# Attention with three score banks, maxima turned by DMA and weight sums inverted by DMA

## What was changed

All of it is in the attention function. A third score bank takes the bank that the spread sums and the turned maxima used, and in the last step and a half the sweep's banks join. TensorE's list in a tile becomes two scores, a part of the sweep, two scores, the mix of the tile before. The maxima, negated by VectorE, are written transposed to DRAM by a DMA of single elements and read back as rows; GpSimd cuts them into pieces. The sums' inverses go to DRAM and come back broadcast to the rows they scale, and GpSimd multiplies, where TensorE spread them and VectorE multiplied. Values are copied once per head group instead of once per step. SyncE's list has another order, and all loops are written out.

```diff
+    RING = 3
+    ROOMY = (STEPS - 1) * TURN - LEAD * HG
...
-        ps_score = [ps(f"ps_score{k}", [P, CW]) for k in range(2)]
+        ps_score = [ps(f"ps_score{k}", [P, CW]) for k in range(RING)]
         ps_sweep = [ps(f"ps_sweep{k}", [P, 2, CW]) for k in range(2)]
         ps_out = ps("ps_out", [P, CW])
-        ps_misc = ps("ps_misc", [P, CW])
...
+        spare = [ps_sweep[k][:, a, :] for k in range(2) for a in range(2)]
+        banks = [t[:] for t in ps_score] + spare
+        ring = [(ROOMY + n) % RING for n in range(RING)] + list(range(RING, RING + len(spare)))
...
+        def turn_max(sp, i):
+            sp.wait_ge(max_ready, i + 1)
+            sp.dma_start(g.max_rows[:].rearrange("k p -> p k"), neg_max[:], allow_slow_non_contiguous=True).then_inc(max_out, 16)
+            sp.wait_ge(max_out, 16 * (i + 1))
+            if i > 0:
+                sp.wait_ge(cut, 4 * i)
+            sp.dma_start(neg_rows_f[:], g.max_rows[:]).then_inc(max_in, 16)
+        def invert_sums(sp, i):
+            sp.wait_ge(out_copied, i + 1)
             for h in range(HG):
                 sp.dma_start(sums[32 * h:32 * (h + 1), :], mixed[32 * h + D:32 * h + D + 1, :]).then_inc(sums_in, 16)
-            hold(sp, inv_ready, m + 1)
-            hold(sp, spread, m)
+            sp.wait_ge(inv_ready, i + 1)
+            sp.dma_start(g.inv_flat[:].rearrange("(p c) -> p c", c=CW // 32), inv[:]).then_inc(inv_out, 16)
+            sp.wait_ge(inv_out, 16 * (i + 1))
+            if i > 0:
+                sp.wait_ge(normed, i)
             for h in range(HG):
-                sp.dma_start(inv_rows[32 * h + D:32 * h + D + 1, :], inv[32 * h:32 * (h + 1), :]).then_inc(inv_back, 16)
+                sp.dma_start(inv_rows[32 * h:32 * h + D, :],
+                             g.inv_flat[h * CW:(h + 1) * CW].rearrange("(a n) -> a n", a=1).to_broadcast([D, CW])
+                             ).then_inc(inv_back, 16)
...
-                def turn(i):
-                    hold(sp, scored, (i - 3) * TURN)
-                    load_q(sp, i)
-                    invert_sums(sp, i - 4)
-                with sp.Fori(1, NG - 1) as gg:
-                    for r in range(QC):
-                        turn(gg * QC + r)
-                    load_k(sp, gg + 1)
-                with sp.Fori(STEPS - QC, STEPS) as i:
-                    turn(i)
-                with sp.Fori(STEPS - QC, STEPS - 1) as i:
-                    invert_sums(sp, i)
+                turn_max(sp, 0)
+                for i in range(STEPS):
+                    if i > 0:
+                        if i + 3 < STEPS:
+                            sp.wait_ge(scored, i * TURN)
+                            load_q(sp, i + 3)
+                        if i % QC == 0 and i // QC + 1 < NG:
+                            load_k(sp, i // QC + 1)
+                        invert_sums(sp, i - 1)
+                    if i + 1 < STEPS:
+                        turn_max(sp, i + 1)
...
+                def cut_max(i):
+                    pool.wait_ge(max_in, 16 * (i + 1))
+                    if i > 0:
+                        pool.wait_ge(m_in, 16 * MR * i)
+                    pool.tensor_copy(neg_parts[:, 0, :], neg_rows_f[:]).then_inc(cut, 1)
+                    pool.wait_ge(cut, 4 * i + 1)
+                    pool.tensor_tensor(neg_rest[:], neg_rows_f[:], neg_parts[:, 0, :], ALU.subtract).then_inc(cut, 1)
+                    pool.wait_ge(cut, 4 * i + 2)
+                    pool.tensor_copy(neg_parts[:, 1, :], neg_rest[:]).then_inc(cut, 1)
+                    pool.wait_ge(cut, 4 * i + 3)
+                    pool.tensor_tensor(neg_parts[:, 2, :], neg_rest[:], neg_parts[:, 1, :], ALU.subtract).then_inc(cut, 1)
+                    pool.wait_ge(cut, 4 * i + 4)
                     for part in range(MR):
                         pool.dma_start(q6[MAX_ROW + part:MAX_ROW + part + 1, ds(i % 4, 1), :, :].rearrange("r a h n -> r (a h n)"),
                                        neg_parts[:, part, :]).then_inc(m_in, 16)
...
+                def normalise(i):
+                    pool.wait_ge(inv_back, 64 * (i + 1))
+                    pool.tensor_tensor(g.mixed[:, i // QC, (i % QC) * CW:(i % QC + 1) * CW], mixed[:], inv_rows[:],
+                                       ALU.mult).then_inc(normed, 1)
...
+                for i in range(STEPS - 1):
                     for kt in range(KT):
-                        pool.wait_ge(prob_slots, 2 + i * KT + kt + 1)
-                        copy_v(i + 1, kt)
-                        if kt == 11:
-                            neg_rows(i + 1)
+                        if (i + 1) % QC == 0:
+                            pool.wait_ge(mixes, i * KT + kt + 1)
+                            copy_v(i + 1, kt)
+                        if kt == 8 and i > 0:
+                            normalise(i - 1)
+                        if kt == 12:
+                            cut_max(i + 1)
+                normalise(STEPS - 2)
...
                 def score(i, kt, h):
                     u = i * TURN + kt * HG + h
-                    if not roomy(i, kt):
-                        pe.wait_ge(score_slots, u + 1)
-                    elif roomy(i, kt - 1):
-                        pe.wait_ge(score_slots, u - 1)
-                    elif h < 2:
-                        pe.wait_ge(score_slots, u + 1)
+                    if before[u] is not None:
+                        pe.wait_ge(exped, before[u] + 1)
                     else:
-                        pe.wait_ge(sweep_slots, 2 + STEPS * SWEEP)
-                    nc.tensor.matmul(score_bank(i, kt, h),
-                                     k6[0:KR, (i // QC) % 2, h, kt * P:(kt + 1) * P], q6[0:KR, i % 4, h, :],
-                                     start=True, stop=True).then_inc(scored, 1)
+                        if u >= RING:
+                            pe.wait_ge(reduced, STEPS * SWEEP)
+                    nc.tensor.matmul(banks[score_bank(u)], k6[0:KR, (i // QC) % 2, h, kt * P:(kt + 1) * P],
+                                     q6[0:KR, i % 4, h, :], start=True, stop=True).then_inc(scored, 1)
                 def sweep(i, kt):
                     h0, t, quarters = sweep_part(kt)
                     for n, c in enumerate(quarters):
-                        pe.wait_ge(sweep_slots, i * SWEEP + 2 * kt + n + 1)
+                        s = i * SWEEP + 2 * kt + n
+                        if s >= 2:
+                            pe.wait_ge(reduced, s - 1)
...
-                    pe.wait_ge(score_slots, 2 + i * TURN + (kt + 1) * HG)
-                    pe.wait_ge(v_ready, i * KT + kt + 1)
-                    if kt == 0:
+                    pe.wait_ge(exped, i * TURN + (kt + 1) * HG)
+                    pe.wait_ge(v_ready, (i // QC) * KT + kt + 1)
+                    if kt == 0 and i > 0:
                         pe.wait_ge(out_copied, i)
                     for h in range(HG):
                         ins = nc.tensor.matmul(ps_out[32 * h:32 * (h + 1), :], vcur[:, kt, h, :], probs[:, kt % 2, h, :],
                                                start=(kt == 0), stop=(kt == KT - 1))
-                    ins.then_inc(prob_slots, 1)
-                def turn_max(i):
-                    pe.wait_ge(max_ready, i + 1)
-                    nc.tensor.transpose(ps_misc[0:KT, 0:P], row_max[:], g.ident[:]).then_inc(max_turned, 1)
-                def spread_sums(i):
-                    pe.wait_ge(inv_back, 64 * (i + 1))
-                    nc.tensor.matmul(ps_misc[:], g.spread[:], inv_rows[:], start=True, stop=True).then_inc(spread, 1)
-                def turn(i, first=False, ahead=2):
-                    pe.wait_ge(m_in, (i + 1) * 48)
+                    ins.then_inc(mixes, 1)
+                def turn(i):
+                    pe.wait_ge(m_in, 16 * MR * (i + 1))
                     for kt in range(KT):
-                        early = 4 if roomy(i, kt) else 2
-                        for h in range(early):
+                        for h in range(2):
+                            score(i, kt, h)
+                        if kt < LEAD:
+                            if i + 1 < STEPS:
+                                sweep(i + 1, kt + LEAD)
+                        elif i + 2 < STEPS:
+                            if kt == LEAD:
+                                pe.wait_ge(q_in, (i + 3) * 16 * LOADS)
+                                pe.wait_ge(k_in, ((i + 2) // QC + 1) * 16 * LOADS)
+                            sweep(i + 2, kt - LEAD)
+                        for h in range(2, HG):
                             score(i, kt, h)
                         if kt > 0:
                             mix(i, kt - 1)
-                        elif not first:
...
+                        elif i > 0:
                             mix(i - 1, KT - 1)
-                        for h in range(early, HG):
-                            score(i, kt, h)
-                        if kt < KT - LEAD:
-                            if ahead >= 1:
```

(219 more changed lines are left out.)

## The computation

```python
scale = W ** (-0.5)
q, k, v = jnp.split(x @ w_qkv, 3, axis=2)
q = q.reshape(B, S, H, D)
k = k.reshape(B, S, H, D)
attn_score = jnp.einsum('binh,bjnh->bijn', q, k) * scale
attn_weight = jax.nn.softmax(attn_score, axis=2)
out = jnp.einsum('bijn,bjnh->binh', attn_weight, k)
out = out.reshape(B, S, W)
return out @ w_out
```

## Baseline

| what | measured |
|---|---|
| median of three timed runs | 1884.45 us (1881.32 to 1926.33) |
| the profiled execution | 1883.42 us, span 1881.7 us |
| busy in the span: TensorE, VectorE, ScalarE, GpSimd | 90%, 70%, 59%, 21% |
| stretch from 300 to 1250 us: TensorE, VectorE, ScalarE busy | 917.67, 796.46, 705.35 us |
| granted TensorE clock in that stretch | 1.00 |
| median from issue to landing of one of the 12 key loads of a head group | 5.6 us |
| two successive steps' query loads start at | 953.84 and 1000.77 us |

### One profiled run, no edit

The page is one execution under the profiler, slowest core; times in us unless marked ns, Lnnn a source line. Parts: engine busy times, 40 slices in busy tenths (PEclk is TensorE's granted clock), DMA queues, the critical chain, the costliest instruction groups (busy, mean ns, idle before and its releaser), DMA issues. The chain is left out here.

```text
span 1881.7 us, 34976 instructions
## 1 busy us (share of the span) xinstructions
PE 1685.5 (90%) x9772; PEld 722.2 (38%) x9773; DVE 1316.4 (70%) x2262; ACT 1117.9 (59%) x2031; POOL 398.7 (21%) x798
## 2 busy tenths in 40 slices
PE   6895899999999999999999999999865899999992
PEld 2340122222222222222222222222854889999992
DVE  4659888888888888888888888870458456444462
ACT  2240577777777777777777777778318434444440
POOL 7301011111111111111111111110000445555561
PEclk9695899999999999999999999999868999999996
DMA  4165000020002000200020000000350222222225
GB/s 136 57 161 118 17 10 10 10 44 10 10 10 43 10 10 10 43 10 10 10 43 10 10 10 10 1 2 1 110 165 16 36 31 38 38 39 36 36 37 147
DMA packets 77767, 72.96 MB, mean 39 GB/s; under 512 B 21970, under 2 KB 70402, under 8 KB 77682
## 3 DMA queue, kind: packets, MB, share of 16 engines
q1 hardware_dynamic: 60210, 54.35, 11.7%
q0 software_dynamic: 17472, 17.42, 5.7%
HBM read 44.99 MB, written 26.05 MB: 38 GB/s over the span
## 5 line engine op out<-in xcount | busy, mean ns | idle before, releaser
L708 DVE TENSOR_REDUCE part_max<-ps_sweep 128x2 f32<-128x1024 f32 x768 | 902.2, 1220 | 164.4 <-PE ps_sweep L587 161.6
L681 ACT ACTIVATE probs<-ps_score 128x512 f32<-128x512 f32 x1488 | 806.6, 595 | 274.7 <-PE ps_score L577 269.4
L577 PE MATMUL ps_score<-q_pieces,k_pieces 112*128 112x512 bf16 x1488 | 508.2, 387 | 30.4 <-ACT probs L681 1.6
L600 PE MATMUL ps_out<-probs,v_group 128*32 128x512 f32 x3072 | 409.5, 605 | 4.9 <-ACT mixed L673 4.4
L577 PEld LDWEIGHTS ps_score<-q_pieces,k_pieces 112*128 112x128 bf16 x1488 | 112.9, 96 | 593.5 <-ACT probs L681 573.2
L587 PE MATMUL ps_sweep<-k_pieces,q_pieces 48*128 48x512 bf16 x1536 | 248.9, 396 | 32.1 <-DVE part_max L708 28.4
L544 POOL COPY v_group<-v_all 128x64 f32 (+1 forms) x384 | 88.5, 237 | 881.0 <-PE ps_out L600 881.0
L1430 ACT ACTIVATE mixed_all<-ps_h 128x768 f32 (+1 forms) x71 | 57.6, 811 | 214.0 <-PE ps_h L1339 210.8
L1338 PE MATMUL ps_h<-e_x_t_a,mixed_all 128*128 128x128 f32 x852 | 168.1, 279 | 2.8 <-DVE e_x_t_b L1451 2.0
L1347 PE MATMUL ps_y<-w_all,mixed_all 128*128 x852 | 155.4, 332 | 13.9 <-issue 12.2
L1339 PE MATMUL ps_h<-e_x_t_b,mixed_all 65*128 65x128 f32 x852 | 167.1, 277 | 0.0
(11 more groups left out here) (262 smaller groups left out, 1264.5 us busy)
## 6 DMA issues: line engine op xcount, KB each, us to landing
qk_parts<-qk_parts_sb SPq DMA_DIRECT2D x24, 384.0 KB, 3.0
k_pieces<-qk_parts SPq DMA_DIRECT2D x72, 128.0 KB, 5.6
q_pieces<-qk_parts SPq DMA_DIRECT2D x288, 32.0 KB, 1.8
w_all<-in_w_dram SPq DMA_DIRECT2D x8, 576.0 KB, 8.2
expert_sums<-zero_rows SPq DMA_DIRECT2D x1, 3072.0 KB, 11.2
x_rows<-x SPq DMA_DIRECT2D x8, 384.0 KB, 2.6
w_a<-in_w_dram SPq DMA_DIRECT2D x8, 384.0 KB
f_sums<-expert_sums SPq DMA_DIRECT2D x8, 384.0 KB, 7.3
```

What stands on the lines that cost most here:

```text
L577: nc.tensor.matmul(score_bank(i, kt, h), k6[0:KR, (i // QC) % 2, h, kt * P:(kt + 1) * P], q6[0:KR, i % 4, h, :], start=True, stop=True).th ...
L600: ins = nc.tensor.matmul(ps_out[32 * h:32 * (h + 1), :], vcur[:, kt, h, :], probs[:, kt % 2, h, :], start=(kt == 0), stop=(kt == KT - 1))
L681: nc.scalar.activation(probs[:, kt % 2, h, :], score_bank(i, kt, h), ACT.Exp, scale=SCALE).then_inc(score_slots, 1)
L708: nc.vector.tensor_reduce(part_max[:, h0:h0 + 2, t, c], ps_sweep[n][:], AX.X, ALU.max).then_inc(sweep_slots, 1)
```

## Expected

It took TensorE's own work, about 2.55 us a key tile, as the bound once the ring of waits was gone. About 124 us less on steps and 40 back on key loads led to 1,805 us, between 1,755 and 1,875.

## On the chip

The kernel now needs 2.8% less time.

The changed kernel takes 1838.62 us (median; 1817.78 to 1873.0), the kernel before in the same comparison 1884.42 us. The ratio is 0.9723, with an interval from 0.9677 to 0.977: faster by 2.8%, where 1,805 us was predicted. The profiled execution took 1835.93 us.

What follows compares the result with a forecast made beforehand.

Steps and rivals of the forecast that it cites:

- The third bank and the new order let scores run ahead: Steady key tile: scores and mix no longer wait in a ring on the exponentials; 2.88 us falls to 2.58.
- What remains is TensorE's own work: Steady key tile: mix, two score pairs and sweep, about 2.55 us, VectorE's 2.36 close below; 2.58 taken.
- the 124 taken for 22: Attention steps: each falls from 46.9 us to about 41.3, so 22 steps give back about 124 us.
- 40 us back: Four steps loading keys: VectorE stands about 10 us each for weight sums behind the key load; 40 us lost.
- some microseconds: Turning of maxima: 2,048 pieces of 4 bytes at about 9 ns each, inside the eight tiles left to it.
- the rival forecast: Turning of maxima: writes take 25 us or more, TensorE waits some 12 each step; about 2,060 us; slower overall 0.12.

## Afterwards

### Why the prediction was right on the gain and too high on its size

The main cause is the third score bank. A step (512 queries of four heads) goes through 16 tiles of 128 keys; in a tile TensorE makes four score tiles, a part of the sweep that finds the maxima, and the mix of the exponentials with the values. With the third bank TensorE's scores no longer wait for the exponentials of the scores just before, a key tile goes from 2.89 to 2.62 us and a step from 47.07 to 42.0. With the whole change but two banks, a tile took 2.95 us, a step 47.23, and the kernel 1938.95 us, 2.5% more than the kernel before. Four steps that stand 10 us or more for the weight sums, and a wait of 13.2 us before the first scores, gave back about half of what the bank brought.

- "The third bank and the new order let scores run ahead": right for the bank, wrong for the order in all but the end. With the old order and three banks a tile still took 2.61 us and a step 42.51, so that the order is worth 0.5 us a step. Only in the last step and a half, without the sweep, did it count: the last step took 40.33 us in the old order and 32.12 in the new.
- "What remains is TensorE's own work", at 2.58 us a tile: right. Measured were 2.61 to 2.63, and with VectorE's work nearly halved a tile still took 2.61. The step came out at 42.0 us where 41.3 was taken, from a base of 47.07; 21 steps gave 108.9 us instead of the 124 taken for 22.
- In four steps VectorE stands about 10 us for the weight sums, because the next keys are loaded ahead of them, "40 us back": the mechanism was right and the term too small. VectorE stood 10.07 to 11.43 us, but the steps grew by 12.1 to 13.2 us, 50.3 in all: TensorE came back at a granted clock of 0.50 for 5 to 7 us. With the keys loaded later in SyncE's list these steps fell from 54.6 to 47.8 us on average, and the kernel to 1803.47 us, of which 8 us are a shorter stage before attention.
- The missing term is the first step. The first maxima were ready at 190.0 us, but the DMA that turns them stood behind stores and weight loads in SyncE's list until 202.1 us, and TensorE waited 13.2 us for them. With that DMA put first, 8.9 us came back.
- Turning the maxima by 4-byte writes to DRAM costs "some microseconds": wrong in size, right in effect. The writes took 12.0 us to land in the step looked at, and with the read back, the cutting and the loading of the pieces, about 18 us passed of the 20 that there were before the next step's first score. So in ordinary steps TensorE loses less than 1 us on them, and the rival forecast that it would stand 12 us each time didn't come about. That this term came out at nothing is luck: some 2 us more (an estimate from these times) and every step would have paid.
- Taken together, 124 us less and 40 more give 1,800 us, and the prediction doesn't say where its other 5 come from. Rounded, the sum misses 15 us on the steps, 10 on the key steps and 7 in the first step. In the profiled execution another 10.6 us were lost in the stage before attention, which the change doesn't touch and whose length varied by the same 10 us between executions of the variants; about 6 came back in the last two steps and behind them.

### What to carry to other kernels

Where a producer and a consumer take turns on two banks and a third piece of work stands between them in the producer's list, write out the ring of waits: one more bank is worth the part of the ring that is not the producer's own work. Here the list's order was worth 0.5 us a step beside it while the sweep was in the list, and 0.6 us a tile in the last step, without the sweep. Then follow each engine's list for anything long that moved ahead of something that is waited for at a fixed place; SyncE's list of DMAs counts, in its first turn and in its rare turns too. A stall of TensorE cost more than its length here, since the clock came back later than the work: steps with stalls of 8.9 to 10.3 us grew by 12.1 to 13.2, and, with the keys loaded later, steps with stalls of 2.5 to 4.8 us by 4.7 to 7.0.

### What the runs showed of the hardware that was not expected

A store of 2,048 single elements to DRAM keeps the DMA engines busy for little more than a microsecond and yet lands late. DMA from 327 to 340 us in the changed kernel: the busy tenths in slices of 0.325 us, the queue, and the issue with its time to landing.

```profile
DMA  0000477710000000000000000000000000000000
...
q1 hardware_dynamic: 2064, 0.01, 7.1%
...
max_rows<-neg_max SPq DMA_DIRECT2D x1, 8.0 KB, 12.0
```

The packets are through at about 329.9 us, 2.5 us after the issue at 327.45, and the completion comes at about 339.4. All 24 such stores of this trace took 11.1 to 12.1 us. Counting packets, as the prediction did, priced the wrong part. The Trainium skill, "DMA: Bandwidth & Descriptors", says in "Rules for kernel authors" that a strided last dimension becomes one descriptor per element; the trace agrees, with 72,257 packets under 512 bytes where there were 21,970, and 24 turnings of 2,048 elements are 49,152. The same page of the Trainium skill, under "Anatomy of one DMA — SWDGE (gpsimd) path", puts most of the fixed cost, about 2 us, of a DMA that GpSimd issues into the receipt of the last write, heaviest for HBM. This store is issued by SyncE; in the trace its end, too, is the long part, but 9.5 of the 12.0 us lie behind the packets, and no run shows what they are spent on.

A small DMA beside a large one on another queue landed much later than alone: 8.1 us instead of 1.6 for three rows of 4 KB, with the key load running beside them, and 5.6 us beside the stores of zeros.
